# A DLRM tower in fp32 on one core: one-hot look-ups of field pairs in fp32 on two column tiles, and inner products on four quarters of the array

**Profiler page.** The page is one execution under the profiler, slowest core; times in us unless marked ns, Lnnn a source line. Parts: engine busy times, 40 slices in busy tenths (PEclk is TensorE's granted clock), DMA queues, the critical chain, the costliest instruction groups (busy, mean ns, idle before and its releaser), DMA issues.

```text
span 378.0 us, 4628 instructions
## 1 busy us (share of the span) xinstructions
PE 348.8 (92%) x1784; PEld 125.0 (33%) x1784; DVE 277.1 (73%) x287; ACT 45.4 (12%) x73; POOL 171.0 (45%) x261
## 2 busy tenths in 40 slices
PE   0864886899999999999999999999999999999997
PEld 0532332433333333333333333333333333333342
DVE  3999998569687777866758877796778788878420
ACT  2112310111010030101010120000000000300142
POOL 6888888506788775544535553252344100000000
PEclk9978898999999999999999999999999999999999
DMA  5355632012162421121122112220221000000000
GB/s 186 90 167 163 180 125 62 14 57 69 30 264 76 134 74 28 58 69 33 46 71 69 45 37 66 69 69 10 65 68 59 10 2 0 2 1 0 2 0 0
DMA packets 11448, 24.29 MB, mean 64 GB/s; under 512 B 3857, under 2 KB 3857, under 8 KB 11298
## 3 DMA queue, kind: packets, MB, share of 16 engines
q1 hardware_dynamic: 7330, 19.79, 15.6%
q0 software_dynamic: 4096, 4.20, 5.4%
HBM read 23.98 MB, written 0.00 MB: 63 GB/s over the span
## 4 chain that ended last, share of the span: by engine, by line
PE 86%; DVE 9%; DMA 2%; ACT 1%; issue 1%; SPq 0%
PE y_ps L491 46%; PE z_ps L515 24%; DVE one_hot L392 7%; PE t_ps L470 4%; PE y_ps L523 3%; PE t_ps L446 3%; PE t_ps L461 2%; DMA table<-in_small_tables 2%; PE y_ps L498 2%; PE y_ps L553 2%; DVE x L401 1%; DVE table_parts L386 1%; DVE prod L422 1%; PE t_ps L559 0%; ACT x L326 0%
## 5 line engine op out<-in xcount | busy, mean ns | idle before, releaser
L422 DVE TENSOR_TENSOR prod<-y_ps,x 128x1024 f32<-128x1024 f32 x190 | 220.8, 1218 | 61.6 <-PE y_ps L491 58.6
L491 PE MATMUL y_ps<-x,w_sb 64*128 64x512 f32 x760 | 185.5, 617 | 12.1 <-DVE prod L422 5.1
L302 POOL DMA_INDIRECT rows<-in_tbl,ids_sb x128 | 126.0, 984 | 124.0 <-PE y_ps L491 92.7
L491 PEld LDWEIGHTS y_ps<-x,w_sb 64*128 64x128 f32 x760 | 67.1, 188 | 117.2 <-issue 59.1
L515 PE MATMUL z_ps<-prod,selector 128*32 128x512 f32 x780 | 94.3, 598 | 0.0
L297 POOL MEMSET spacer<- 128x256 f32 x127 | 44.3, 349 | 0.2
L515 PEld LDWEIGHTS z_ps<-prod,selector 128*32 128x32 f32 x780 | 20.4, 109 | 67.0 <-issue 36.3
L392 DVE TENSOR_SCALAR one_hot<-ids_all,numbers 128x512 fp32r<-128x512 int32 x64 | 34.4, 607 | 0.0
L446 PE MATMUL t_ps<-one_hot,table_parts 128*128 128x512 f32 x56 | 18.6, 479 | 14.0 <-DVE one_hot L392 9.7
L328 ACT ACTIVATE x<-t_ps 128x512 f32<-128x512 f32 x15 | 9.0, 599 | 156.4 <-PE t_ps L461 151.4
L446 PEld LDWEIGHTS t_ps<-one_hot,table_parts 128*128 128x128 f32 x56 | 11.9, 226 | 21.6 <-issue 12.7
(11 more groups left out here) (36 smaller groups left out, 59.8 us busy)
## 6 DMA issues: line engine op xcount, KB each, us to landing
w_sb<-in_w_units SPq DMA_DIRECT2D x25, 512.0 KB
ids_all<-in_ids_one_hot SPq DMA_DIRECT2D x8, 256.0 KB
table<-in_small_tables SPq DMA_DIRECT2D x8, 256.0 KB
rows<-in_tbl,ids_sb POOLq DMA_INDIRECT x128
w_sb<-in_w SPq DMA_DIRECT2D x1, 1792.0 KB
w_sb<-in_w SPq DMA_DIRECT2D x1, 512.0 KB
ids_sb<-in_ids SPq DMA_DIRECT2D x1, 80.0 KB, 2.0
z_sb<-in_dense_t SPq DMA_DIRECT2D x1, 32.0 KB
```

The source lines that it names most:

```text
L302: pool.indirect_dma_start(rows[:, n % ROW_SLOTS, bt, h * D:(h + 1) * D], None, tables[f], bass.IndirectOffsetOnAxis(ap=ids_sb[:, bt, f:f + ...
L422: dve.tensor_tensor(prod[:, at:at + 2, :], y_ps[:, s % Y_SLOTS], leaf, ALU.mult).then_inc(prod_ready, 1)
L491: ins = pe.matmul(y_ps[:, slot, h, :], w_sb[own, c % W_SLOTS, at:at + P], x[own, m, :], start=True, stop=True)
```

**Timings so far.**

| what | before |
|---|---|
| median of 3 runs | 380.26 us (380.23 to 380.48) |
| profiled execution | 379.78 us, span 378.0 us |
| mean granted TensorE clock | 0.982 |
| TensorE matmul busy | 348.8 us (92%) |
| VectorE busy | 277.1 us (73%) |
| ScalarE busy | 45.4 us (12%) |
| GpSimd busy | 171.0 us (45%) |

**Reference program.**

```python
# ids (512, 40); 40 tables of 64 columns with 1000 to 125000 rows; W (780, 64, 64)
e = jnp.stack([tbl_f[ids[:, f]] for f in range(40)], axis=1)   # (512, 40, 64)
i_idx, j_idx = np.triu_indices(40, k=1)                        # 780 pairs of fields
viW = jnp.einsum('bpd,pde->bpe', e[:, i_idx, :], W)
z = jnp.einsum('bpe,bpe->bp', viW, e[:, j_idx, :])             # (512, 780)
h = jnp.concatenate([z, dense_ctx], axis=1)
h = jnp.maximum(h @ W_top1 + b_top1, 0.0)                      # 796 -> 512
h = jnp.maximum(h @ W_top2 + b_top2, 0.0)                      # 512 -> 256
y = h @ W_top3
```

**Patch.**

- Look-ups take both fields of a pair at once, in plain fp32: the table goes into TensorE as it was loaded, field 0 on the column tile that writes partitions 0 to 63 of PSUM and field 1 on the other. The split into high and low parts, its copies and the adding of the parts are gone, and ScalarE copies the whole pair into `x`.
- VectorE makes the one-hot rows of a pair in four groups of two row numbers, for both fields. The rows of pairs 0, 2 and 4 (look-ups 0 to 2) are made ahead of its first step, those of pair 6 at step 3. Rows of the next pair overwrite a group once the look-up has read it. The look-up of pair 6 stands at step 10 (before: fields 12 and 13 at step 14), that of pair 4 at step 2.
- Ids of both fields of a pair are loaded ahead of their tables, on semaphores of their own.
- The four matmuls of an inner unit use the four quarters of the array, with weights, `x_mix` and the layout of the weights changed to fit.
- GpSimd's spacer between gathers has 128 columns in place of 256.

```diff
 MIX_SLOTS = 2
-LEADS = {2: 0, 3: 1, 4: 1, 5: 1, 6: 2}
 LEAD = 3
+
+EARLY_JOBS = {0: [("look", 0), ("look", 2), ("turn", 1)], 2: [("look", 4), ("turn", 3)], 10: [("look", 6), ("turn", 5)]}
+EARLY_PAIRS = 7
+ROWS_AT = {0: (0, 1, 2), 3: (3,)}
+TK_STEP = 2
 PARTIAL_PAIRS = 2
 PARTIAL_EVERY = 6
-SPACER = 256
+SPACER = 128
 PACED_FROM = 9
...
     a = 4 * unit[1]
-    return [(1 - n % 2, n // 2, n % 2, 2 * (a + n) + 1 - n % 2, 2 * (a + n) + n % 2) for n in range(4)]
+    return [(n % 2, n // 2, n % 2 ^ n // 2, 2 * (a + n) + n % 2, 2 * (a + n) + 1 - n % 2) for n in range(4)]
 
...
     jobs_at = [[] for _ in range(STEPS)]
-    jobs_at[0] = [("look", 0), ("look", 1), ("turn", 1)]
-    for k in range(2, NP):
-        at = FIRST[k] - LEADS.get(k, LEAD)
-        jobs_at[at] += [("look", 2 * k), ("look", 2 * k + 1)] if k in ONE_HOT_PAIRS else [("turn", k)]
+    for at, jobs in EARLY_JOBS.items():
+        jobs_at[at] += jobs
+    for k in range(EARLY_PAIRS, NP):
+        jobs_at[FIRST[k] - LEAD].append(("turn", k))
     for q, s in INNER_AT.items():
...
         numbers = sb("numbers", [P, TK])
-        ids_all = sb("ids_all", [P, 2, B], I32)
-        table = sb("table", [P, 2, TK * D])
-        table_parts = sb("table_parts", [P, 2, TK, 2 * D], F32R)
+        ids_all = sb("ids_all", [P, 2, 2, B], I32)
+        table = sb("table", [P, 2, 2, TK, D])
         w_sb = sb("w_sb", [P, W_SLOTS, CHUNK * P])
...
 
-        with nc.sbuf_tensor("one_hot", [P, 2, TK, B], F32R) as one_hot:
+        with nc.sbuf_tensor("one_hot", [P, 2, TK, B], F32) as one_hot:
             pass
...
         def wait_x(eng, k):
-            if k in ONE_HOT_PAIRS:
-                wait_turn_done(eng, TURN_SEQ["look", 2 * k + 1])
-            else:
-                wait_turn_done(eng, TURN_SEQ["turn", k])
+            wait_turn_done(eng, TURN_SEQ["look" if k in ONE_HOT_PAIRS else "turn", k])
 
...
 
-            def load_table(n):
+            def load_tables(n):
                 if n >= 2:
-                    sp.wait_ge(one_hot_made, 2 * (n - 1))
-                sp.dma_start(ids_all[:, n % 2, :],
-                             ids_one_hot[n:n + 1, :].to_broadcast([P, B])).then_inc(table_loaded[n % 2], 16)
-                sp.dma_start(table[:, n % 2, :], small_tables[n]).then_inc(table_loaded[n % 2], 16)
+
+                    sp.wait_ge(turned, TURN_SEQ["look", LOOKS[n - 2]] + 1)
+                for h in range(2):
+                    sp.dma_start(ids_all[:, n % 2, h, :],
+                                 ids_one_hot[2 * n + h:2 * n + h + 1, :].to_broadcast([P, B])
+                                 ).then_inc(looked_loaded[n % 2], 16)
+                for h in range(2):
+                    sp.dma_start(table[:, n % 2, h, :, :], small_tables[2 * n + h]).then_inc(table_loaded[n % 2], 16)
 
             sp.dma_start(ids_sb[:], ids.rearrange("(t p) f -> p t f", p=P)).then_inc(ids_loaded, 16)
             sp.dma_start(numbers[:], row_numbers).then_inc(numbers_loaded, 16)
-            load_table(0)
-            load_table(1)
+            load_tables(0)
+            load_tables(1)
             load_weights(0)
-            load_table(2)
-            load_table(3)
             for c in range(1, CHUNKS):
+                if c + 1 < len(LOOKS):
+                    load_tables(c + 1)
                 load_weights(c)
-                for n in range(2 * c + 2, min(2 * c + 4, len(LOOKS))):
-                    load_table(n)
                 if c == 5:
...
         def _(act):
-            def high_table(n):
-                act.wait_ge(table_loaded[n % 2], 32 * (n // 2 + 1))
-                if n >= 2:
-                    act.wait_ge(turned, TURN_SEQ["look", LOOKS[n - 2]] + 1)
-                own = D * (n % 2)
-                act.activation(table_parts[:, n % 2, :, own:own + D],
-                               table[:, n % 2, :].rearrange("p (k d) -> p k d", d=D),
-                               ACT.Copy).then_inc(table_high, 1)
-
             def copy_turn(job):
                 n = TURN_SEQ[job]
                 if job[0] == "partial" and job[1]:
                     return
                 act.wait_ge(turned, n + 1)
-                if job[0] == "look":
-                    k, h = divmod(job[1], 2)
-                    own = slice(D * h, D * h + D)
-                    act.activation(x[own, k, :], turn_ps(n)[own, :], ACT.Copy).then_inc(high_copied, 1)
-                elif job[0] == "turn":
+                if job[0] in ("look", "turn"):
                     act.activation(x[:, job[1], :], turn_ps(n), ACT.Copy).then_inc(turn_on_act, 1)
...
                 for n in range(4):
-                    k, own = 4 * q + n, slice(D * (n % 2), D * (n % 2) + D)
+
+                    k, into, other = 4 * q + n, D * (n % 2 ^ n // 2), D * (1 - n % 2)
                     wait_x(act, k)
-                    act.activation(x_mix[own, q % MIX_SLOTS, n // 2, :], x[own, k, :],
+                    act.activation(x_mix[into:into + D, q % MIX_SLOTS, n // 2, :], x[other:other + D, k, :],
                                    ACT.Copy).then_inc(mixed, 1)
 
             def save_bank(r):
                 act.wait_ge(round_summed, r + 1)
                 act.activation(z_sb[:, r // BANK_ROUNDS, :], z_ps[:], ACT.Copy).then_inc(z_saved, 1)
 
-            high_table(0)
-            high_table(1)
             for s in range(STEPS):
                 for job in JOBS_AT[s]:
                     if job[0] == "mix":
                         mix(job[1])
                     else:
                         copy_turn(job)
-                        if job[0] == "look" and LOOKS.index(job[1]) + 2 < len(LOOKS):
-                            high_table(LOOKS.index(job[1]) + 2)
                 if (r := round_at(s)) is not None and r % BANK_ROUNDS == BANK_ROUNDS - 1:
...
 
-            def compare_ids(n):
-                own, other = D * (n % 2), D * (1 - n % 2)
-                dve.wait_ge(table_high, n + 1)
-                dve.tensor_tensor(table_parts[:, n % 2, :, other:other + D],
-                                  table[:, n % 2, :].rearrange("p (k d) -> p k d", d=D),
-                                  table_parts[:, n % 2, :, own:own + D].bitcast(F32), ALU.subtract)
+            def make_rows(n):
+                slot = n % 2
+                dve.wait_ge(looked_loaded[slot], 32 * (n // 2 + 1))
                 if n == 0:
                     dve.wait_ge(numbers_loaded, 16)
-                for k in range(TK):
-                    ins = dve.tensor_scalar(one_hot[:, n % 2, k, :], ids_all[:, n % 2, :],
-                                            numbers[:, k:k + 1], None, ALU.is_equal)
-                    if k % (TK // 2) == TK // 2 - 1:
-                        ins.then_inc(one_hot_made, 1)
-
-            def fold(p):
-                k, h = divmod(p, 2)
-                own, other = slice(D * h, D * h + D), slice(D - D * h, P - D * h)
-                dve.wait_ge(high_copied, LOOKS.index(p) + 1)
-                dve.tensor_tensor(x[own, k, :], turn_ps(TURN_SEQ["look", p])[other, :], x[own, k, :],
-                                  ALU.add).then_inc(turn_on_dve, 1)
+                for first in range(0, TK, TK_STEP):
+                    if n > 0 and first + TK_STEP < TK:
+
+                        dve.wait_ge(one_hot_used, (TK // TK_STEP - 1) * (n - 1) + first // TK_STEP + 1)
+                    elif n > 0:
+                        dve.wait_ge(turned, TURN_SEQ["look", LOOKS[n - 1]] + 1)
+                    for k in range(first, first + TK_STEP):
+                        for h in range(2):
+                            ins = dve.tensor_scalar(one_hot[:, h, k, :], ids_all[:, slot, h, :],
+                                                    numbers[:, k:k + 1], None, ALU.is_equal)
+                    ins.then_inc(one_hot_made, 1)
 
...
 
-            compare_ids(0)
-            compare_ids(1)
             for s in range(STEPS):
+                for n in ROWS_AT.get(s, ()):
+                    make_rows(n)
                 for job in JOBS_AT[s]:
-                    if job[0] == "look":
-                        fold(job[1])
-                        if LOOKS.index(job[1]) + 2 < len(LOOKS):
-                            compare_ids(LOOKS.index(job[1]) + 2)
-                    elif job[0] == "partial" and job[1]:
+                    if job[0] == "partial" and job[1]:
                         add_partial(job)
...
         def _(pe):
-            def look_up(p, dst):
-                n = LOOKS.index(p)
+            def look_up(pair, dst):
+                n = LOOKS.index(pair)
+                pe.wait_ge(table_loaded[n % 2], 32 * (n // 2 + 1))
                 for k in range(TK):
-                    if k % (TK // 2) == 0:
-                        pe.wait_ge(one_hot_made, 2 * n + 1 + k // (TK // 2))
-                    ins = pe.matmul(dst, table_parts[:, n % 2, k, :], one_hot[:, n % 2, k, :],
-                                    start=(k == 0), stop=(k == TK - 1))
-                ins.then_inc(turned, 1)
```

(32 more changed lines are left out.)

**Forecast.** The prediction took VectorE to lead before 76 us and TensorE, busy without a gap, to bound the rest. From 380.3 us it took 3.9 (inner units) and 4 (start), gave back 1 (clock): 373.4 us, range 369.5 to 379.0.

**After the run.** Change in run time: -2.7%.

| what | before | after |
|---|---|---|
| median | 380.28 us (380.23 to 380.48, 4 runs) | 370.05 us (369.37 to 371.06, 4 runs) |
| ratio after/before | | 0.973, 95% interval 0.9711 to 0.975 |
| span of the profiled execution | 378.0 us | 367.8 us |
| mean granted TensorE clock | 0.982 | 0.991 |
| TensorE matmul busy | 348.8 us | 347.9 us |

The account below looks back on a forecast made before the run.

Parts of the forecast that it names:

- shorter spacers: GpSimd's memsets between gathers: 128 columns in place of 256 changes nothing that is waited for; no gain put down.
- The look-ups: Start of the kernel: step 14 starts near 70.5 us, where before the last look-up freed it at 74.4 us; -4 us.
- the exchange: Look-ups: 11 us of subtractions and folds leave VectorE; TensorE pays 7.4 us a pair against 4.2 us, 13 us in all.
- tiles that do not overlap: Look-ups on TensorE, a way to slower: column tiles not overlapping, 14 to 15 us each, 387 us; slower had chance 0.13.
- The clock: TensorE idle around 41 to 49 us; in such a stage the granted clock was 0.53; 1 us given back.
- The inner products: Inner units on four quarters of the array: 0.95 us each against 1.94 us; the four late units give -3.9 us.

**Why the prediction was right in its direction and missed the main cause.**

The outcome: the kernel went from 380.28 to 370.05 us, ratio 0.973 (0.9711 to 0.975). The forecast was 373.4 us with 369.5 to 379.0, so the time lay in the range. That is in part luck: the sum behind it put the largest gain at nothing and another one too high.

**The main cause is the shorter spacer of GpSimd**, the memset between two gathers. The kernel before with nothing changed but the spacer, 128 columns in place of 256, took 372.58 us, ratio 0.9781: 8.3 of the 10.2 us (7.1 us by the spans of the two profiled executions). Put back to 256 columns in the changed kernel it cost 4 to 5 us (375.65 us, ratio 0.9848); with the short spacer that kernel has VectorE in the lead only at the start and around the rows of the last look-up. The prediction said that shorter spacers change nothing that is waited for. That step failed. It looked at the gathers, and none of them stands in the chain of waits, but not at what GpSimd's memset does to the engine beside it. VectorE's compare of 128x512 takes 0.41 us (3.25 us for eight, where GpSimd did no memset), 0.42 to 0.46 us next to memsets of 128 columns and 0.53 to 0.58 us next to memsets of 256 columns. The memsets stretch too: 0.22 us by themselves and up to 0.41 us next to compares for 128 columns, 0.33 and up to 0.50 us for 256. In 4.7 us the changed kernel gets 11 compares through, and with the spacer at 256 columns again 8. The 64 compares took 34.4 us of VectorE before and 27.5 us after. With the compares of the changed kernel written as fp32r, as before, they took 27.3 us, so the type of their output plays no part.

The Trainium skill says in "SBUF — State Buffer", section "Who interferes with whom", that a tensor_scalar of VectorE can enter a mode that uses the port pair shared with GpSimd, and that whichever of the two starts first holds the pair for its whole instruction. The trace agrees that compares and memsets delay each other (0.41 to 0.57 us, and 0.22 to 0.41 us); no run here shows the ports themselves. It does not agree that every memset costs VectorE the memset's own length: a memset of 128 columns, 0.22 us by itself, cost VectorE 0.06 to 0.08 us in the changed kernel and 0.1 to 0.2 us in the kernel before with the short spacer, and a memset of 256 columns, 0.33 us by itself, about 0.5 us (0.16 us for each of three compares). Why doubling the memset costs so much more is not settled; the traces show four against three compares for each gather and no more.

**Where the gain lies.** All look-ups are done when TensorE starts step 14. Ahead of that point the change won 6.6 us (74.3 to 67.7 us), where the prediction had 4 us less 1 us for the clock. The short spacer alone in the old kernel won 7.1 us there: 5.5 us by the compares, which stood in the chain of waits, and 1.6 us because TensorE, after a wait of 2.2 us in place of 3.9, did its next three groups at a granted clock of 1.00 in place of 0.60, in 2.9 and not 4.5 us. So with the short spacer in both, the kernel with the new look-ups reaches step 14 0.5 us later than the one with the old look-ups.

**The look-ups were sized too high.** The prediction expected 4 us from them, less 1 us for the clock. Alone, with the long spacer and the old inner units, they gave 1.1 us (ratio 0.9972, 0.9959 to 0.9985). Where the prediction had VectorE make the one-hot rows of three pairs from 6.2 us on in 26 us, that run took 27.2 us from 7.2 us on. The old inner unit behind TensorE's wait took 3.68 us and not 1.9 us as at full clock, and the fourth look-up started at 59.9 us and not at 56 us, since TensorE and not VectorE led from step 6 on. Step 14 then came at 73.9 us, where the prediction had 70.5 us. What the prediction had right is the exchange: VectorE lost 11 us of subtractions and folds, and TensorE got look-ups of 7.04 us a pair at full clock (7.4 us was expected, 4.2 us before). Putting VectorE's removed work back into the changed kernel, with nothing waiting for it, cost 2 to 3 us (373.56 us, ratio 0.9798), so most of that work would have been hidden behind TensorE's longer look-ups. The look-ups' column tiles did overlap: the 16 matmuls of a pair took 7.04 us, 0.44 us each, where the prediction had 14 to 15 us for tiles that do not overlap.

**The clock.** The prediction had TensorE idle from about 41 to 49 us and the clock low behind it. A wait of 6.7 us came, to 46.5 us, and the granted clock of the next 4.4 us was 0.63. The inner unit and the selector sum behind the wait took 1.99 and 2.50 us against 1.08 and 1.85 us at full clock: 1.6 us where 1 us was put down.

**The inner products were right in kind and sized 0.5 us too high.** A unit took 1.94 us before and 1.08 us after, where 0.95 us was expected; four late units give 3.4 us, where 3.9 us was put down. With the inner units as before the changed kernel took 374.77 us (ratio 0.9837), and its span was 4.0 us, its median 3.3 us, above that of the changed kernel with nothing but the type of the one-hot rows put back, run on the same chip. The gain came through in full because TensorE is busy without a gap there (263.97 of 264 us from 76 us on). The Trainium skill says in "TensorEngine Tiling (Array Packing)", section "Key Properties", that different tiles load weights and multiply in parallel. The trace agrees: four matmuls on four quarters take 1.08 us, four on two quarters 1.94 us.

Two misses had opposite signs. The look-ups, with what the clock took, and the inner units gave 2.4 us less than their terms (1.1 + 3.4 against 3 + 3.9), and the spacer, set to nothing, gave up to 8.3 us by itself. The parts overlap: measured alone they add up to 12.8 us, together they gave 10.2 us.

**What to carry to other kernels.**

A line of the diff that touches an engine off the critical path still has to be priced by what it does to its neighbours: look for the same instruction of the leading engine with different durations in one trace (here a set of eight compares in 3.25 us and others in 4.25 to 4.6 us), and ask what the other engine did meanwhile. Moving work from the engine that leads to one with room pays only until the second leads: 11 us taken off VectorE (16 operations of 0.69 us) and 11 us put on TensorE (four pairs of 7.04 in place of 4.2 us) gave 1.1 us. When a change has several parts, run each alone, and take each out of the whole, before giving any of them the credit: the spacer was worth 8.3 us alone and 4 to 5 us in the changed kernel.

**What the runs showed of the hardware that was not expected.**

- VectorE's int32 compares of 128x512 and GpSimd's memsets slow each other, in steps: memsets of 128 columns every 1.68 us left VectorE four compares in that time, memsets of 256 columns every 1.72 us three.
- A wait of TensorE can have a price behind it: after 6.7 us of waiting an inner unit and a selector sum took 4.5 us in place of 2.9 us (granted clock 0.63), after 8.8 us an inner unit on two quarters took 3.68 us in place of 1.93 us (0.50). The length of the wait alone does not say whether: in the kernel before with the short spacer the granted clock was 1.00 behind a wait of 2.19 us and 0.55 behind one of 2.35 us.
- fp32 and fp32r as the output of a compare made no difference (27.5 and 27.3 us for 64).
